# The work of a pair of sequences laid over five turns in a new order on every engine

## The diff under test

The turns of every engine are ordered anew. A pair's work now lies over five turns (its statistics and centring, its projection, its attention, its output projection, its routing), the loops run three turns past the last pair, and the tail written out by hand goes. Transposes of x, of q (one bank for each sequence of the pair), of k, the outputs and the gate get banks of their own places, shared with the scores' and q/k/v banks at other times; semaphores that counted over both sequences are split in two. The segment rows of the first two pairs are made by TensorE (a one-hot matrix times the three rows of `w_seg`) and added by VectorE out of PSUM; the other pairs keep the gather. The memsets move from GpSimd to VectorE; loads of weights for q/k/v and the projection move to ScalarE's queue. The expert matrices are loaded straight into the tiles of their low parts once the gathers of sequence 7 have landed, and split in place: high parts one piece a turn in turns 1 to 8, W1's low parts in turns 7 to 10, W2's after the table, as before. `raw` goes; the biases get a tile of their own.

In this diff the removed lines of the four loops are left out (they are in the kernel above), as are the waits of the helpers.

```diff
-        raw = sb("raw", [P, KC, EXPERTS, D])
+        biases = sb("biases", [P, 2, EXPERTS * D])
...
-        b1_f, b2_f = prob_f[:, 0:EXPERTS * D], prob_f[:, EXPERTS * D:2 * EXPERTS * D]
-        coming = raw.rearrange("p k e d -> p (k e d)").rearrange("p (c k d) -> p c k d", c=CBUF, k=TOPK)
+        b1_f, b2_f = biases[:, 0, :], biases[:, 1, :]
+        coming = prob_f.rearrange("p (c k d) -> p c k d", c=CBUF, k=TOPK)
+        seg_ids, seg_one_hot, seg_table = qT[0:SEGS, 0, :].bitcast(I32), qT[0:SEGS, 1, :], y[0:SEGS, 0, :]
...
-        S_BANK, QKV_BANK, T_BANK, V_BANK = 0, 4, 6, 7
+        S_BANK, QKV_BANK, SEG_BANK = 0, 4, 2
+        X_BANK, Q_BANK, K_BANK, V_BANK = 4, (3, 7), 0, (7, 1)
+        HEADS_BANK, Y_BANK, PROJ_BANK = 6, 7, 6
+        X2_BANK, GATE_BANK, PLACE_BANK = 2, 5, 6
...
             positions(0)
+            sp.dma_start(seg_ids, seg_rows.partition_broadcast(SEGS)).then_inc(seg_rows_in, 16)
+            sp.dma_start(seg_table, w_seg).then_inc(seg_rows_in, 16)
+            positions(1)
             sp.dma_start(sidx[:], seg_idx).then_inc(seg_ids_in, 16)
-            positions(1)
-            sp.dma_start(gam[:], gamma.partition_broadcast(P)).then_inc(constants_in, 16)
-            sp.dma_start(bet[:], beta.partition_broadcast(P)).then_inc(constants_in, 16)
-            sp.dma_start(wq[:], w_qkv.rearrange("(k p) n -> p k n", p=P)).then_inc(wq_in, 16)
-            positions(2)
-            for k in range(KC):
-                sp.dma_start(raw[:, k], w1.rearrange("e (k p) d -> k p e d", p=P)[k]).then_inc(w1_in, 16)
-            positions(3)
-            sp.dma_start(wp[:], w_proj.rearrange("(k p) n -> p k n", p=P)).then_inc(wp_in, 16)
-            positions(4)
-
-            sp.wait_ge(expert_weights_cut, 8)
-            for k in range(KC):
-                sp.dma_start(raw[:, k], w2.rearrange("e (k p) d -> k p e d", p=P)[k]).then_inc(w2_in, 16)
-
-            sp.wait_ge(outputs_ready, 2 * PAIRS)
+            sp.dma_start(gam[:], gamma.partition_broadcast(P)).then_inc(norms_in, 16)
+            sp.dma_start(bet[:], beta.partition_broadcast(P)).then_inc(norms_in, 16)
+            for n in range(2, len(POS)):
+                positions(n)
+
+            sp.wait_ge(segments_added[7], 16)
+            for dst, src, done in ((w1_lo, w1, w1_in), (w2_lo, w2, w2_in)):
+                for k in range(KC):
+                    sp.dma_start(dst[:, k, :].bitcast(F32).rearrange("p (e d) -> p e d", e=EXPERTS),
+                                 src.rearrange("e (k p) d -> k p e d", p=P)[k]).then_inc(done, 16)
             sp.dma_start(b1_f, b1.rearrange("e d -> (e d)").partition_broadcast(P)).then_inc(biases_in, 16)
             sp.dma_start(b2_f, b2.rearrange("e d -> (e d)").partition_broadcast(P)).then_inc(biases_in, 16)
+            sp.wait_ge(filled, 4)
+            sp.dma_start(x_rows[EXPERTS * CAP:, :].rearrange("(n p) c -> p n c", p=P),
+                         bc(pad_rows[:], SPARE, 1)).then_inc(padding_written, 16)
             write_padding(sp, 0, 4)
...
...
+            for i in range(-3, PAIRS + 4):
+                if live(i + 1):
+                    embedding_power(i + 1)
+                if 2 <= i + 2 < PAIRS:
+                    segments(i + 2)
+                if live(i + 1):
+                    attention_power(i + 1)
+                if live(i + 3):
+                    words(i + 3)
+                if live(i - 4):
+                    scatter(i - 4)
                 if live(i - 2):
                     expert_power(i - 2)
...
+            def segment_rows(p):
+
+                for a in range(2):
+                    t = 2 * p + a
+                    last = nc.tensor.matmul(ps[:, SEG_BANK + p, a * D:(a + 1) * D], seg_one_hot[:, t * P:(t + 1) * P],
+                                            seg_table, start=True, stop=True)
+                last.then_inc(seg_product, 1)
+
+
+            pe.wait_ge(seg_rows_in, 32)
+            pe.wait_ge(seg_picked, 1)
+            for p in range(FIRST):
+                segment_rows(p)
+            for i in range(-1, PAIRS + 3):
+                if live(i - 3):
+                    expert_transposes(i - 3)
+                if live(i - 1):
+                    values(i - 1, 1)
+                if live(i):
+                    q_transposes(i, 0)
+                    q_transposes(i, 1)
+                if live(i - 3):
+                    gate(i - 3)
+                if live(i - 1):
+                    output_transposes(i - 1, 0)
                 if live(i + 1):
                     attention_transposes(i + 1)
...
+                if live(i):
+                    scores(i, 0)
                 if live(i - 1):
...
+                    output_transposes(i - 1, 1)
                 if live(i + 1):
                     queries_keys_values(i + 1)
...
+                if live(i - 3):
+                    before(i - 3)
                 if live(i - 1):
                     normalised_transposes(i - 1)
...
+                if live(i):
+                    scores(i, 1)
+                    values(i, 0)
+                if live(i - 1):
+                    projection(i - 1)
+                if live(i + 1):
+                    k_transposes(i + 1)
+
+            pe.wait_ge(places_ready, PAIRS)
...
+                copy(parts[0][:, c * PIECE:(c + 1) * PIECE], parts[1][:, c * PIECE:(c + 1) * PIECE].bitcast(F32),
+                     expert_weights_high)
+
+            for i in range(-1, PAIRS + 3):
+                if live(i):
+                    keys(i)
+                if live(i - 3):
+                    expert_input(i - 3)
+                if live(i + 1):
+                    normalised(i + 1)
+                if live(i - 1):
+                    outputs(i - 1, 1)
+                    high_weights(i - 1)
                 if live(i + 1):
                     attention_input(i + 1)
...
+                if live(i):
+                    probabilities(i, 0)
                 if live(i - 2):
                     expert_rows(i - 2)
                 if live(i + 1):
...
+                    squares(i + 1)
+                    value_columns(i + 1)
+                if live(i - 1):
+                    projection_input(i - 1)
                 if live(i + 1):
                     roots(i + 1)
...
+                if live(i):
+                    probabilities(i, 1)
+                    outputs(i, 0)
...
+            V.memset(half[:], -0.5).then_inc(half_ready, 1)
+            V.memset(tiny[:], 1e-30).then_inc(tiny_ready, 1)
             V.memset(seen[:], 0.0).then_inc(seen_ready, 1)
+            V.memset(vz[:], 0.0).then_inc(filled, 1)
+            V.memset(pad_rows[:, 0:D], 0.0).then_inc(filled, 1)
+            V.memset(pad_rows[:, D:D + 1], NO_TOKEN).then_inc(filled, 1)
+            V.memset(pad_rows[:, D + 1:ROW], 0.0).then_inc(filled, 1)
+            dve.wait_ge(filled, 4)
+            V.memset(vz_v[:, :, :, :, HD:HD + 1], 1.0).then_inc(vz_ready, 1)
+            dve.wait_ge(seg_rows_in, 32)
+            dve.wait_ge(table_in, 16)
+            V.tensor_scalar(seg_one_hot, seg_ids, cf[0:SEGS, C_ROW:C_ROW + 1], None, ALU.is_equal).then_inc(seg_picked, 1)
...
+                V.tensor_tensor(parts[1][:, a:b], parts[1][:, a:b].bitcast(F32), parts[0][:, a:b].bitcast(F32),
...
+            def add_segments(p):
+
+                x = h[:, 2 * p:2 * p + 2, :]
+                for t in (2 * p, 2 * p + 1):
+                    dve.wait_ge(words_added[t], 16)
+                dve.wait_ge(seg_product, p + 1)
+                V.tensor_tensor(x, x, ps[:, SEG_BANK + p, :].rearrange("p (a d) -> p a d", a=2),
+                                ALU.add).then_inc(segments_summed, 1)
...
+            for i in range(-2, PAIRS + 7):
+                if live(i - 3):
+                    expert_means(i - 3)
+                if live(i + 1):
+                    embedding_centred(i + 1)
+                if live(i - 2):
+                    normalise_outputs(i - 2)
+                if 0 <= i - 7 < PIECES:
+                    low_weights(w1_f, i - 7, i - 6)
+                if live(i + 1):
+                    embedding_scaled(i + 1)
+                    attention_statistics(i + 1)
+                if live(i):
+                    squared_norms(i)
+                if live(i - 4):
+                    places(i - 4)
+                if live(i):
+                    rotate_keys(i)
+                    norms(i)
+                if 0 <= i + 2 < 2:
+                    add_segments(i + 2)
+                if live(i):
+                    stage_queries(i)
                 if live(i - 2):
                     residual(i - 2)
+                if live(i + 1):
+                    attention_means(i + 1)
+                if live(i - 2):
+                    expert_statistics(i - 2)
+                if live(i):
+                    rotate_queries(i, 0)
                 if live(i + 2):
...
+                    embedding_statistics(i + 2)
+                if live(i):
+                    rotate_queries(i, 1)
```

(169 more changed lines are left out.)

301 lines of the change are left out of this document (75 added, 226 removed).

## The program it belongs to

```python
emb = W_word[src] + W_pos[:seq_len][None, :, :] + W_seg[seg]
h = (emb - mu) * rsqrt(var + 1e-6) * gamma + beta          # the embedding
h = h + attn(layernorm(h), Wq, Wkv, Wproj)                 # 16 heads of 16, 4 key/value heads
h = h + ffn(layernorm(h), W_gate, b_gate, W1, b1, W2, b2)  # 8 experts, the best 2 for each token

# attn: q and k divided by (norm + 1e-6) per head, rotary embedding, causal mask of 128 columns,
#       softmax, product with v, y @ Wproj.T
# ffn:  scores = x @ W_gate + b_gate; top-2 values and experts;
#       out = sum over the two of value * (relu(x @ W1[e] + b1[e]) @ W2[e] + b2[e])
```

## The kernel as it stood

| what | before |
|---|---|
| time, median of 3 runs | 351.49 us (350.94 to 355.65) |
| profiled execution | 351.77 us, span 350.0 us, mean granted TensorE clock 0.832 |
| TensorE busy (matmul) | 233.0 us, 67% of the span |
| VectorE busy | 208.1 us, 59% |
| ScalarE busy | 130.7 us, 37% |
| GpSimd busy | 141.0 us, 40% |

### Its profile

How to read it: one execution, slowest core, us unless ns; L and a number is a source line. 1 busy time by engine, 2 the same in 40 slices (tenths; PEclk the granted TensorE clock), 3 DMA queues, 4 the chain that set the end, 5 groups by cost and what they waited for, 6 DMA issues and landing times.

```text
span 350.0 us, 5730 instructions
## 1 busy us (share of the span) xinstructions
PE 233.0 (67%) x1394; PEld 164.5 (47%) x1394; DVE 208.1 (59%) x737; ACT 130.7 (37%) x263; POOL 141.0 (40%) x137
## 2 busy tenths in 40 slices
PE   0003369695979799697889875321999999999000
PEld 0002133253536364363646355220899999998000
DVE  0036656354694848759363332465688888888285
ACT  1024136355554726665473632100333334333000
POOL 3768475784406051240503132172045454545200
PEclk9999859787887969898796986555799999999755
DMA  5993874252301010010100053045235454552497
GB/s 167 324 262 50 229 194 60 38 69 31 45 4 60 0 47 15 1 62 1 62 0 31 30 182 120 0 138 153 61 107 150 132 142 106 138 126 71 115 347 266
DMA packets 30652, 36.18 MB, mean 103 GB/s; under 512 B 3998, under 2 KB 28320, under 8 KB 30368
## 3 DMA queue, kind: packets, MB, share of 16 engines
q1 hardware_dynamic: 18240, 19.20, 18.7%
q0 software_dynamic: 8016, 12.63, 15.5%
q10 hardware_dynamic: 4368, 4.02, 3.5%
HBM read 23.33 MB, written 13.42 MB: 105 GB/s over the span
## 4 chain that ended last, share of the span: by engine, by line
PE 49%; DVE 13%; issue 12%; DMA 10%; ACT 7%; POOL 6%; SPq 1%; POOLq 0%; DVEq 0%; ACTq 0%
PE ps L615 7%; PE ps L464 6%; PE ps L465 5%; PE ps L466 5%; PE ps L592 5%; DMA raw<-y_rows 4%; PE ps L677 3%; PE ps L511 3%; PE ps L513 3%; PE ps L698 2%; DMA h<-w_pos 2%; ACT prob L752 2%; POOL h L354 2%; PE ps L541 2%; POOL x_rows L400 2%
## 5 line engine op out<-in xcount | busy, mean ns | idle before, releaser
L446 POOL DMA_INDIRECT y_rows<-yd,to_row x39 | 38.2, 980 | 49.5 <-DVE yd L1252 47.4
L400 POOL DMA_INDIRECT x_rows<-rows,dest x32 | 32.4, 1011 | 46.9 <-DVE dest L1108 39.6
L752 ACT ACTIVATE prob<-ps,rn 128x512 f32<-128x512 f32 x64 | 38.6, 686 | 12.6 <-PE ps L513 12.6
L373 POOL TENSOR_TENSOR rstd<-var_e,half 128x2 f32<-128x2 f32 x16 | 13.3, 831 | 56.0 <-DVE var_e L966 51.5
L740 ACT ACTIVATE xT_hi<-ps 128x256 fp32r<-128x256 f32 x39 | 15.0, 386 | 42.4 <-PE ps L677 42.4
L354 POOL DMA_INDIRECT h<-w_word,widx x16 | 25.5, 1591 | 10.1 <-DMA h<-w_pos 6.3
L474 PE MATMUL ps<-cf,xn 128*128 128x128 f32 x32 | 6.4, 336 | 34.0 <-ACT xn L768 31.4
L354 POOL DMA_INDIRECT h<-w_seg,sidx x16 | 26.4, 1648 | 4.5 <-issue 4.3
L464 PE MATMUL ps<-w_hi,xT_hi 128*128 x78 | 26.1, 334 | 0.5 <-ACT xT_hi L740 0.5
L592 PE MATMUL ps<-wp,yT 128*128 128x256 f32 x64 | 25.8, 576 | 0.0
L930 DVE BATCH_NORM_STATS2 bn<-h 128x6 f32<-128x256 f32 x32 | 12.0, 418 | 22.6 <-DMA h<-w_seg,sidx 22.3
(11 more groups left out here) (124 smaller groups left out, 582.2 us busy)
## 6 DMA issues: line engine op xcount, KB each, us to landing
qst<-x_rows SPq DMA_DIRECT2D x39, 129.0 KB, 2.3
raw<-w SPq DMA_DIRECT2D x4, 1024.0 KB, 13.7
raw<-y_rows SPq DMA_DIRECT2D x16, 256.0 KB, 5.9
prob<-b SPq DMA_DIRECT2D x2, 1024.0 KB, 6.3
out<-h ACTq DMA_DIRECT2D x8, 256.0 KB, 5.5
h<-w_pos SPq DMA_DIRECT2D x3, 512.0 KB, 11.5
x_rows<-pad_rows ACTq DMA_DIRECT2D x1, 903.0 KB, 10.9
y_rows<-yd,to_row POOLq DMA_INDIRECT x39, 3.3
```

The lines of the kernel that those rows point to most:

```text
L400: nc.gpsimd.indirect_dma_start(out=x_rows, out_offset=bass.IndirectOffsetOnAxis(ap=dest[:, t, k:k + 1], axis=0), in_=rows[:, t % (2 * RBUF ...
L446: nc.gpsimd.indirect_dma_start(out=y_rows, out_offset=bass.IndirectOffsetOnAxis(ap=to_row[:, t:t + 1], axis=0), in_=slot_y[:, n, :], in_of ...
L752: nc.scalar.activation(prob[:, a, g, :], bank(S_BANK + g), ACT.Exp, scale=rn[:, p % 2, c:c + 1]).then_inc(probs_ready, 1)
```

## On the chip

New time over old: 0.8431, so faster.

The changed kernel takes 297.64 us (median of 4 runs, 296.02 to 297.78), the kernel before 351.88 us (350.94 to 355.65): a ratio of 0.8431 with a 95% interval of 0.8363 to 0.85, 54 us less. The profiled execution has a span of 295.7 us at a mean granted clock of 0.892.

What follows compares the result with a forecast made beforehand. The prediction took the turns to be led by TensorE, idle while waiting for ScalarE and VectorE copies. Turns 28 us, start 8 and drain 4 sum to 40 us less; with 5 charged for new waits, 316 us, between 303 and 334.

Steps and rivals of the forecast that it cites:

- the size of a turn: Eight turns ahead of the slots: 17 us each instead of 20.5, 3.5 us less in each, 28 us in all.
- The sentence that denser work might get a better clock: In the turns: less than 17.7 us where denser work also gets the clock of 0.94 rather than 0.78.
- The charge of 5 us for new cross-engine waits: Taken off the summed gain of 40 us: new waits between engines keep 5 us of it.
- the sentence that ScalarE's added split pieces fit its idle time: In the turns: the added pieces, about 1 us a turn, cost nothing because ScalarE has idle time for them.
- The start: First pair's wait for segment gathers, landed at 23.05: statistics start near 15 us instead, 8 us sooner.
- The drain: From the last pair's values at 203.46 to the first slot's load at 241.97, 38.5 us: 4 us less.
- The slots and the end: The phases behind the first 242 us: they keep their work.
- The strongest way to the other side: In-order engines, five pairs deep, stop each other: turns of 22 us, no faster drain, about 356 us; slower by over 2%: 0.04.

## Afterwards

### Why the prediction had the direction and fell 18 us short

The forecast was 316 us, between 303 and 334; measured were 297.64, below that range. Its statement was that TensorE leads in the turns and waits for ScalarE and VectorE, and that the new order takes those waits off. That part came true: the idle time of six turns fell from 20.0 to 4.7 us, and in the later turns TensorE was busy from end to end.

**The main cause of the measured gain** is that the turns got short: 40.8 of the 54.3 us between the profiled spans. A later turn went from 20.6 to 14.9 us, of which 2.4 us is idle time gone and 3.3 us is the same matmuls done faster, 18.2 us of busy time becoming 14.9, because the granted clock of the turn went from 0.83 to 1.00. Both have one root, the long waits. With one group of score matmuls moved so that TensorE waits 2.0 us for the exponentials in each turn and 1.1 us for a copy in six of them, the changed kernel took 333.3 us, with a clock of 0.94 in the turns; with transposes that nobody reads put into the longer wait it took 323.3 us at 1.00, 10 us less for more work. The kernel before, with its wait ahead of the gate filled in the same way, took 343.3 us instead of 351.6; it had a clock of 1.00 in two turns in a row, and the projection behind the wait took 1.89 rather than 3.31 us.

The Trainium skill, in "TensorE: Matmul & The Clock Gate", Part 1: The HAM clock gate, says that a monitor sets the clock by how busy the engine has been recently, half rate when idle and 2.4 GHz when busy. The traces of this case agree: 1.87 against 1.06 us for the same eight matmuls behind a wait and without one.

**The step that failed is the size of a turn: "with TensorE's work alone a turn would take about 17.7 us", and from it the 17 us that the sum took.** It scaled busy time that had been measured at a mean clock of 0.86, and treated it as the amount of work. The two windows of 30 us that it rested on had mean clocks of 0.78 and 0.94, so part of their matmuls ran at 1.2 GHz; at the full clock the work of a turn was 14.9 us. The sentence that denser work might get a better clock was there and was worth 0.7 us in the sum instead of 2.8. By the work at full clock and no wait, eight turns of 14.9 us would have been 45 us shorter than eight of 20.5, instead of the 28 forecast.

**The charge of 5 us for new cross-engine waits** was also wrong in the later turns: they have none. The one large new wait is 3.1 us in an early turn, where TensorE waits for a copy that ScalarE makes behind its first split piece of W1, which itself waits for the load; it lies inside the 40.8 us. So the sentence that ScalarE's added split pieces fit its idle time failed in that turn and held in the later ones. Together, 28 less 5 were forecast for the turns and 40.8 came: 17.8 us, nearly all of the miss.

**The start** was forecast 8 us sooner and came 7.8 us sooner, in part by luck. The forecast let the second word gather land 6.87 us after its issue and the statistics start near 15; they started at 17.07, 6.1 us sooner than before, since VectorE got the gathered rows only at 16.35, 8.7 us after the issue. The missing 1.7 us came from something that the forecast did not have: GpSimd made the next inverse square root ahead of its word gathers, and VectorE's wait for it fell from 2.66 to 0.18 us. With the segment rows of the first two pairs gathered again the kernel took 303.3 us, 5.7 us more, and its first normalised rows came 5.3 us later; the other changes at the start were not run alone.

**The drain** was forecast 4 us shorter, as the last pair's work alone, and came out 4.9 us shorter (38.5 to 33.6). The size was near, the reason was not: behind the last values the changed kernel still has the gates of the last three pairs (at 155.85, 167.01 and 172.88 us). What made it shorter was not tested. **The slots and the end** were to stay and did (108.0 and 107.3 us).

**The strongest way to the other side**, engines five pairs deep that stop each other in every turn, did not come. But one misplaced line goes a good part of the way: the moved score matmuls alone gave back 36 of the 54 us.

**More PSUM banks or the new order?** With one bank for both query transposes, and the first scores behind both rotations for it, the kernel took 301.8 us, so that bank is worth 4.2 us; with the gate moved up behind its transposes it took 302.6 us, 5.0 us more. These two are worth little next to the 36 us of the scores, because the waits that they bring are 0.7 to 0.9 us long and the clock stayed at 1.00 behind them. The other banks, and the new orders of ScalarE and VectorE, were not taken back alone, so how the rest of the gain divides between them is open. A faster clock alone gives only part: in the old order, TensorE's own work got 12.4 us shorter over five turns when its wait was filled, and only 5.1 us of that reached the time, since VectorE's choice of experts and ScalarE's copies then ended last. The new order took the waits off and so gained both.

### What to carry to other kernels

Before scaling TensorE's busy time to a new order, bring it to the full clock: compare the same group of matmuls in front of and behind a wait (here 1.06 and 1.87 us), and take the smaller as the work. A wait of about 2 us in a turn cost more than itself, because the clock fell behind it; one of 0.7 to 0.9 us cost 1.0 to 1.1 us here, at an unchanged clock. So take off the long waits first, by putting the matmuls of other pairs between a product and the copy that it needs. Filling a wait with matmuls nobody needs shows in one run how much of the time is the clock (10 us in the changed kernel with its scores together); it is a measurement more than a cure, for in the old order other engines' waits took back 7 of 12 us.

### What the runs showed of the hardware that was not expected

The clock in a turn is not set by the sum of the idle time alone. The kernel before idled 2.4 us of a 20.6 us turn and had 0.83; the changed kernel with the scores together idled 3.4 us of 19.7 and had 0.94; two kernels with one wait of 0.7 to 0.9 us in a turn had 1.00, and so had the kernel with the scores together and its long wait filled, though a wait of 1.1 us was left in its turns. In both of the first two the slow matmuls stand behind a wait of 2 us (1.95 and 2.04), but for longer in the first: the clock averaged 0.58 over 8.2 us behind the wait, while in the other it was 0.64 over 4.3 us and 0.95 in the 3 us after that. What makes the one stretch longer was not settled by these runs.
